# Row normalisations as Identity activations of ScalarE, in a gated cross-attention and expert layer on eight cores

### Which function is being tuned?

```python
x = x + jnp.tanh(g_xattn[0]) * _L0_xattn_ref(_layernorm(x), ctx, ctx)
x = x + jnp.tanh(g_ffn[0]) * _L0_ffn_ref(_layernorm(x), ...)

def _layernorm(x, axis=-1, eps=1e-05):
    m = jnp.mean(x, axis=axis, keepdims=True)
    v = jnp.var(x, axis=axis, keepdims=True)
    return (x - m) / jnp.sqrt(v + eps)

def _L0_xattn_ref(q, k, v):           # 8 heads, split along the sequence: 32 rows each
    qh = q.reshape(b * h, d // h, m)  # kh, vh alike
    qk = jnp.einsum('bdm,bdn->bmn', qh, kh) * scale
    ret = jnp.einsum('bmn,bcn->bcm', softmax(qk), vh)

# _L0_ffn_ref: 8-way router, best 6, six routed experts silu(x Wgate) * (x Wup) @ Wdown,
# and one shared expert silu(x Ws_up) @ Ws_down
```

### What was edited?

The normalisations of groups 1 to 3 (GpSimd, L475) and all four second normalisations (VectorE, L722) become ScalarE activations: Identity with `scale = rs` and `bias = -mean * rs`. VectorE writes `-mean` in `stats`; GpSimd multiplies it by `rs`. The reused one-column tiles get new waits. The slot numbers are other ones.

```diff
-         (1, 1, 2, 6, 14, 17, 6, 11, 15, 17, 22, 22, 22, 22))
-VALS_AT = (0, 29, 55, 60)
-STAT_AT = (8, 28)
-PREP_AT = (0, 24, 34)
-STACKS = (31, 4, 6, 8)
...
-SPLITS = (55, 56, 56, 58, 64, 81)
-UP_FILL = (88, 93, 89, 92)
-WARM = 35
-FILLS = (33, 4, 4, 3, 32, 30, 0, 11, 77, 28, 12, 6, 14, 21, 146, 149, 228, 215, 207, 205, 214, 199)
...
+         (0, 0, 0, 0, 0, 16, 3, 8, 15, 18, 18, 20, 21, 22))
+VALS_AT = (0, 27, 54, 62)
+STAT_AT = (12, 28)
+PREP_AT = (3, 23, 34)
+STACKS = (20, 2, 4, 7)
...
+SPLITS = (54, 55, 56, 59, 76, 91)
+UP_FILL = (90, 93, 88, 90)
+WARM = 31
+FILLS = (30, 16, 6, 14, 68, 65, 39, 14, 86, 32, 0, 3, 30, 17, 140, 134, 233, 215, 247, 187, 161, 250)
...
# GpSimd, stat1
                     pool.wait_ge(ln1_mv, g + 1)
+                    wait(pool, qn_rdy, g)
                     gp.tensor_tensor(rs1[:], ve1[:], mhalf[:], ALU.pow).then_inc(ln1_rs, 1)
                     if g > 0:
+                        pool.wait_ge(ln1_rs, g + 1)
+                        gp.tensor_tensor(nb1[:], nm1[:], rs1[:], ALU.mult).then_inc(ln1_nb, 1)
...
# GpSimd, prep
-                        pool.wait_ge(ln1_rs, g + 1)
-                        gp.tensor_scalar(normed(g)[:], xa[:, g, :], mv1[:, 0:1], rs1[:], ALU.subtract, ALU.mult)\
-                            .then_inc(qn_rdy, 1)
...
# GpSimd, stat2
+                    wait(pool, n2_rdy, piece[1])
                     gp.tensor_tensor(rs2[:], ve2[:], mhalf[:], ALU.pow).then_inc(ln2_rs, 1)
+                    pool.wait_ge(ln2_rs, piece[1] + 1)
+                    gp.tensor_tensor(nb2[:], nm2[:], rs2[:], ALU.mult).then_inc(ln2_nb, 1)
...
# ScalarE, prep (g > 0)
+                        act.wait_ge(ln1_nb, g)
+                        nc.scalar.activation(normed(g)[:], xa[:, g, :], ACT.Identity, bias=nb1[:], scale=rs1[:])\
+                            .then_inc(qn_rdy, 1)
...
# ScalarE, new piece scale2
+                    nc.scalar.activation(n2[:], xa[:, g, :], ACT.Identity, bias=nb2[:], scale=rs2[:]).then_inc(n2_rdy, 1)
...
# VectorE, stats
+                v.tensor_scalar(nm[:], mv[:, 0:1], -1.0, None, ALU.mult)
...
# VectorE, stat2 and scale2
+                    wait(dve, n2_rdy, g)
...
-                    v.tensor_scalar(n2[:], xa[:, g, :], mv2[:, 0:1], rs2[:], ALU.subtract, ALU.mult).then_inc(n2_rdy, 1)
```

More of the change, by code:

```diff
@@ L56 @@
 PRESUM = 1
-TAILS = ((2, 0, 2, 4, 4, 10, 4, 11, 12, 14, 16, 18, 19, 22),
[3 rows of a table removed]
-VALS_AT = (0, 29, 55, 60)
-STAT_AT = (8, 28)
-PREP_AT = (0, 24, 34)
-STACKS = (31, 4, 6, 8)
[L66 to L69, removed]
-SPLITS = (55, 56, 56, 58, 64, 81)
-UP_FILL = (88, 93, 89, 92)
-WARM = 35
-FILLS = (33, 4, 4, 3, 32, 30, 0, 11, 77, 28, 12, 6, 14, 21, 146, 149, 228, 215, 207, 205, 214, 199)
-ROWS_AT = (4, 4)
-SMALL_LD = 7
+TAILS = ((2, 0, 2, 0, 8, 10, 3, 6, 12, 13, 17, 18, 20, 22),
[3 rows of a table added]
+VALS_AT = (0, 27, 54, 62)
+STAT_AT = (12, 28)
+PREP_AT = (3, 23, 34)
+STACKS = (20, 2, 4, 7)
+SMALL = 29
+BIAS = 35
+ZERO = 89
+DERIVE = 91
+SPLITS = (54, 55, 56, 59, 76, 91)
+UP_FILL = (90, 93, 88, 90)
+WARM = 31
+FILLS = (30, 16, 6, 14, 68, 65, 39, 14, 86, 32, 0, 3, 30, 17, 140, 134, 233, 215, 247, 187, 161, 250)
+ROWS_AT = (4, 8)
+SMALL_LD = 8
 SUP_LD = 4
@@ L235, in build @@
         mv1, ve1, rs1 = sb("mv1", [P, 2]), sb("ve1", [P, 1]), sb("rs1", [P, 1])
+        nm1, nb1, nm2, nb2 = (sb(n, [P, 1]) for n in ("nm1", "nb1", "nm2", "nb2"))
         mv2, ve2, rs2 = sb("mv2", [P, 2]), sb("ve2", [P, 1]), sb("rs2", [P, 1])
@@ L275, in build @@
         stk0 = [sem(f"stk0_{j}") for j in range(HG)]
-        low_rdy = sem("low_rdy")
+        low_rdy, ln1_nb, ln2_nb = sem("low_rdy"), sem("ln1_nb"), sem("ln2_nb")
         stk_dma = [sem(f"stk_dma{j}") for j in range(HG)]
@@ L564, in _ @@
                             .then_inc(stk0[0], 1)
+                    else:
+                        if g == 2:
+                            act.wait_ge(stk0[0], N_ENGINE[0])
+                            act.wait_ge(low_rdy, HG - 1)
+                        elif g == 3:
+                            act.wait_ge(q_rdy, 2)
+                        act.wait_ge(ln1_nb, g)
+                        nc.scalar.activation(normed(g)[:], xa[:, g, :], ACT.Identity, bias=nb1[:], scale=rs1[:])\
+                            .then_inc(qn_rdy, 1)
                     act.wait_ge(qn_rdy, g + 1)
@@ L604, in _ @@
                     nc.scalar.activation(rb[:], ps_m[b][:], ACT.Copy, scale=tg[:, 0:1]).then_inc(m_free[b], 1)
+                elif kind == "scale2":
+                    g = piece[1]
+                    act.wait_ge(ln2_nb, g + 1)
+                    if g > 0:
+                        act.wait_ge(m_full, misc[("norm2", g - 1)][0] + 1)
+                    else:
+                        act.wait_ge(q_rdy, 1)
+                    nc.scalar.activation(n2[:], xa[:, g, :], ACT.Identity, bias=nb2[:], scale=rs2[:]).then_inc(n2_rdy, 1)
                 elif kind == "norm2":
@@ L662, in _, with stats @@
             v.memset(still[:], 0.0).then_inc(still_rdy, 1)
-            def stats(src, mv, ve, factor, ready):
+            def stats(src, mv, nm, ve, factor, ready):
                 link(v.bn_stats(st6[:], src))
@@ L677, in _ @@
                     wait(dve, qn_rdy, g)
-                    stats(xa[:, g, :], mv1, ve1, float(HR), ln1_mv)
+                    stats(xa[:, g, :], mv1, nm1, ve1, float(HR), ln1_mv)
                 elif kind == "prep" and piece[1] == 0:
@@ L713, in _ @@
                     dve.wait_ge(x2_rdy, g + 1)
[L714 to L721, removed]
-                    v.tensor_scalar(n2[:], xa[:, g, :], mv2[:, 0:1], rs2[:], ALU.subtract, ALU.mult).then_inc(n2_rdy, 1)
+                    wait(dve, n2_rdy, g)
+                    stats(xa[:, g, :], mv2, nm2, ve2, 1.0, ln2_mv)
                 elif kind == "low2":
```

### Where does the old version spend its time?

One profiled execution on the slowest core, in us unless ns is written; L12 is line 12 of the kernel. 1 busy time (PEld: TensorE's weight loads), 2 busy tenths in 40 slices (PEclk: granted clock), 3 DMA queues, 4 the chain that ended last, 5 costly groups with the idle time before them and its releaser, 6 DMA issues. The chain is left out here.

```text
span 236.0 us, 3441 instructions; the slowest of 8 cores (234.4 to 236.0 us)
## 1 busy us (share of the span) xinstructions
PE 222.0 (94%) x1213; PEld 152.5 (65%) x1216; DVE 113.3 (48%) x201; ACT 110.1 (47%) x193; POOL 146.7 (62%) x130
## 2 busy tenths in 40 slices
PE   8949999998999998799989899999999999999994
PEld 2425653554455353278868688888888888888883
DVE  2448584656786461482295375341342144134304
ACT  4637695859587788322562343233233243333100
POOL 4485878989685999500647849746756664765220
PEclk9985599999999999999999999999999999999999
DMA  6269923333444400499996000000000000000004
GB/s 150 79 146 223 230 44 76 88 96 92 104 98 126 174 3 0 129 284 296 319 264 226 0 4 0 0 0 3 0 0 0 0 3 0 0 0 0 3 0 178
DMA packets 15576, 20.27 MB, mean 86 GB/s; under 512 B 2684, under 2 KB 8856, under 8 KB 15560
## 3 DMA queue, kind: packets, MB, share of 16 engines
q1 hardware_dynamic: 15560, 20.06, 30.8%
HBM read 13.68 MB, written 1.05 MB: 62 GB/s over the span
## 5 line engine op out<-in xcount | busy, mean ns | idle before, releaser
L693 DVE TENSOR_REDUCE negmax<-ps_s 128x1 fp32r<-128x512 f32 x64 | 42.6, 688 | 25.8 <-PE ps_s L871 25.3
L515 POOL TENSOR_TENSOR arena<-probs,arena 128x512 fp32r<-128x512 f32 x30 | 39.2, 1312 | 15.2 <-ACT arena L622 15.2
L622 ACT ACTIVATE arena<-probs 128x512 fp32r<-128x512 f32 x30 | 18.9, 632 | 54.4 <-PE ps_t L813 19.8
L592 ACT ACTIVATE probs<-ps_t 128x512 f32<-128x512 f32 x64 | 36.6, 597 | 9.4 <-PE ps_t L892 8.5
L520 POOL TENSOR_TENSOR arena<-hv,arena 128x512 fp32r<-128x512 f32 x16 | 21.0, 1313 | 25.6 <-DVE arena L798 25.6
L871 PE MATMUL ps_s<-arena 96*128 96x512 f32 x64 | 33.4, 528 | 3.4 <-POOL arena L485 3.2
L892 PE MATMUL ps_t<-arena 97*128 97x512 f32 x64 | 29.4, 461 | 2.9 <-ACT arena L584 1.3
L496 POOL TENSOR_TENSOR sdn_raw<-probs 128x512 f32<-128x512 f32 x16 | 20.4, 1278 | 6.5 <-ACT probs L592 5.1
L871 PEld LDWEIGHTS ps_s<-arena 96*128 96x128 f32 x64 | 13.6, 214 | 16.3 <-issue 7.9
L811 PE MATMUL ps_t<-xt,arena 128*128 128x512 f32 (+1 forms) x64 | 23.4, 365 | 0.7 <-ACT hv L641 0.7
L811 PE MATMUL ps_s<-xt,arena 128*128 128x512 f32 (+1 forms) x64 | 23.5, 367 | 0.1
(11 more groups left out here) (162 smaller groups left out, 411.8 us busy)
## 6 DMA issues: line engine op xcount, KB each, us to landing
arena<-arena SPq DMA_DIRECT2D x81, 64.0 KB, 2.0
probs<-in_L_ffn_Wgate SPq DMA_DIRECT2D x5, 512.0 KB, 10.8
probs<-in_L_ffn_Wup SPq DMA_DIRECT2D x5, 512.0 KB, 10.9
probs<-in_L_ffn_Wdown SPq DMA_DIRECT2D x5, 512.0 KB, 10.9
xa<-in_x SPq DMA_DIRECT2D x4, 256.0 KB, 4.7
ct<-in_ctx SPq DMA_DIRECT2D x4, 256.0 KB, 4.7
sup_raw<-in_L_ffn_Ws_up SPq DMA_DIRECT2D x1, 1024.0 KB, 10.0
sdn_raw<-in_L_ffn_Ws_down SPq DMA_DIRECT2D x1, 1024.0 KB, 12.0
```

What stands on the lines that cost most here:

```text
L515: gp.tensor_tensor(shaped(w_slot(u)[:, 1, :], src), src, shaped(w_slot(u)[:, 0, :], src).bitcast(F32), ALU.subtract).then_inc(wlo_rdy, 1)
L592: nc.scalar.activation(probs[:, g % 2, h % HG, c, :], ps_t[c % 2][:], ACT.Exp).then_inc(t_free, 1)
L622: nc.scalar.activation(shaped(w_slot(u)[:, 0, :], src), src, ACT.Copy).then_inc(whi_rdy, 1)
L693: v.tensor_reduce(negmax[:, h % 2, c:c + 1], ps_s[c % 2][:], axis=AX.X, op=ALU.max, negate=True)\
```

### How fast was the old version?

| | before |
|---|---|
| median of 3 runs | 238.47 us (238.36 to 238.55) |
| profiled execution, its own time | 237.77 us |
| its span, slowest core | 236.0 us |
| TensorE matmul busy | 222.0 us (94%) |
| GpSimd busy | 146.7 us (62%) |
| VectorE busy | 113.3 us (48%) |
| ScalarE busy | 110.1 us (47%) |

### What was predicted before the run?

TensorE was taken as nearly always busy, so gains could come only where it stands still or is slowed, at the attention's start. Sum: 238.5 - 3.3 - 1.8 + 0.6 = 234.0 us; likeliest 233.3, range 230.8 to 237.0.

### Faster or slower?

New time over old: 0.9736, so faster.

The changed kernel takes 231.85 us (231.12 to 232.34 in 4 runs) against 238.42 us for the kernel before in the same comparison: ratio 0.9736, 95% interval 0.9719 to 0.9753. That is 6.6 us faster; 233.3 us had been predicted, with a range of 230.8 to 237.0. Times and medians here leave out executions in which one die ran disturbed.

A forecast was written before the change was run, and what follows sets the result against it.

The forecast's parts named there:

- the largest term: At the start of the attention: TensorE's wait before head 1 mostly goes, 3.3 us off.
- another had the wrong sign: Seven Identity passes added to ScalarE among the exponentials, charged as a loss of 0.6 us.
- The start, by positions: Before head 1: low rows placed ahead of group 1's preparation and fewer warm-up matmuls take 3.3 us off.
- The clock: Behind the head 1 wait: full clock instead of 0.50 gains 3 us, 6 chances in 10, 1.8 in the mean.
- ScalarE would bind next: In the half-clock stretch after head 1's wait: ScalarE, busy 4.92 of 5.00 us, limits the gain from full clock.
- Seven Identity passes on ScalarE: Among the exponentials: some 0.63 us each, 4.4 us in all, mostly hidden under TensorE; 0.6 us charged.
- The passes taken from VectorE give little: Removing passes from VectorE gives little by itself; no separate term in the sum.
- the 233.3 stated as likeliest: Whole kernel: the likeliest case, with the clock kept, a little below the 234.0 us sum.
- its slower case: Gap moves to head 2, clock still falls, half of 4.4 us shows between exponentials: about 240.5 us; slower: 0.12.

### Why was the prediction right on the time and wrong on the reason?

The range held (231.85 us in 230.8 to 237.0) and the direction was right. But the largest term stood for something that gave nothing at the end by itself, another had the wrong sign, and the main cause was not among them. That the sum came near was in good part luck.

The main cause has two parts. First, three GpSimd passes of 2.08 us, the input normalisations of groups 1 to 3, had made ScalarE stand still for 8.3 us in front of its copies of the normalised rows, with the exponentials behind them in its list; the move of these three to ScalarE removes that wait. With the new positions but the old passes the kernel took 236.2 us, with the new positions and just the three input normalisations moved 231.0 us. With three passes of the same length put back on GpSimd as work that nobody waits for, the changed kernel took 230.5 us, so it was the wait and not, at these positions, GpSimd's load. Second, the positions, of which those of the last group's tail show: with only these put back the changed kernel took 236.2 us, and all of that loss lies between the last transposed score of the attention and the first broadcast of a router weight. There TensorE ran out of other work, waited 2.9 us for the last group's second normalisation and went on at a granted clock of 0.50. With the old positions throughout the change's instructions took 238.65 us, no gain (a ratio of 1.003), and with the three input normalisations alone 235.2 us.

By the end of the median core, the three passes are worth 3.7 us at the old positions and 5.3 us at the new ones; the positions are worth 1.6 us with the passes on GpSimd and 3.2 us with them on ScalarE.

- "The start, by positions: 3.3 us off." TensorE had waited 3.16 us for GpSimd ahead of head 1, the second of the 16 heads. Head 1 did start 3.6 us earlier, and the positions alone are enough for that (13.0 us, from 16.8). The step that failed was to carry this through to the end. With the positions alone, of the 3.8 us won 0.7 were left by head 7, given back in ScalarE's next wait. With the start's old positions put back into the changed kernel, head 1 started at 14.8 instead of 13.2 us and the kernel took 232.0 us, the same. And with head 1 left at 16.9 us in the kernel before, but the clock kept by spare matmuls in the gap, head 5 started at 29.9 us, against 32.4 before and 29.0 in the changed kernel.
- "The clock: 1.8 us in the mean, most likely kept." It was not kept: on all eight cores it fell, between 14.3 and 17.3 us, with no standstill of TensorE over 1.3 us from 8 us on, and stood at 0.50 for some 7 to 10 us in place of 10 to 14. The size was about right: with the gap before head 1 filled with spare matmuls, cores that kept full clock ended 2.6 to 2.9 us earlier for some 14 us at half clock, where 3 had been expected. So the 7 us fewer on the median core are worth about 1.4 us (an estimate from those runs). That ScalarE would bind next was right too: at full clock it was busy 4.90 of 5.00 us from 19 to 24 us, and TensorE 3.84. The Trainium skill ("TensorE: Matmul & The Clock Gate", section "HAM oscillation") counts half of the throttled time as lost in a kernel of matmuls. Here it was a fifth, and the measurement decides.
- "Seven Identity passes on ScalarE: 0.6 us lost." The sign was wrong for the three input passes. ScalarE got 0.81 us of work for each (0.63 had been assumed) and lost a wait of 2 to 4 us. The step that failed was to count ScalarE's busy time and not what its idle time waited for: ScalarE's copy of group 1's rows stood 3.84 us behind the removed line, and the three copies 8.4 us by that line's list of waiters (8.3 by ScalarE's own, by rounding). For the four second passes the charge was right in kind at the old positions, where they cost 1.4%, and void at the new ones (ratios of 0.9725 without and 0.9736 with them, their intervals overlapping).
- "The passes taken from VectorE give little." That held at the new positions, as the same two ratios show.
- The sum itself: with the clock kept its terms give 238.5 - 3.3 - 3 + 0.6 = 232.8 us, not the 233.3 stated as likeliest, and its slower case comes to 240.7, not 240.5. Neither changes the account.
- The last tail was not in the sum. From the last transposed score to the first router broadcast the time fell from 40.2 to 38.1 us.

What stays open: how the 1.4% at the old positions splits. The trace shows the second normalisation of group 2 starting 1.4 us after its bias was ready, behind zeroing and a weight split; no run moved only the zeroing. Late falls of the clock may have had their part: with all seven passes moved it fell between 83 and 96 us on all eight cores, with the three input passes alone on three. Nor did a run put back only the positions of the first three groups' tails.

### What carries over to other kernels?

Ask who waits for a line that is to be removed, and what stands behind that waiter in its own list: a pass on an engine that is not the limit can hold up a second engine, and through it the third that sets the time. When a pass moves to another engine, its place in that engine's list is part of the change; the same instructions were worth 0 or 2.6% by their slots. On several cores look at the spread as well, since the slowest one is the time.

### What was not expected of the hardware?

- The granted clock differed from core to core in one execution of one program: with the moved passes at the old positions the cores ended between 232.8 us, at a mean clock of 0.993, and 238.2 us, at 0.971. A change that gains on the median core (234.1 against 235.5 us) can thus show nothing in the time.
- On the slowest core of the changed kernel the clock fell to 0.50 at 15.3 us. In the 3.00 us before, TensorE was busy 2.04 us and waited 0.79 us at most, so a long standstill is not needed for it. With the start's old positions put back, one core's TensorE waited 1.30 us for head 1, and its clock stayed at 1.00 up to 40 us and beyond.
- GpSimd's 128x1 product took 0.19 us where its power took 0.55 us; ScalarE's Identity with a scale and bias from columns took 0.81 us where its plain copy of the same shape took 0.63 us.
